# PSUM banks of stage 1's attention moved, and F1's row maximum split in two

## The chip, the cores and the metric

One Trainium2 chip with 8 cores. Every core runs the same program on one of the 8 sequences of the batch, with no traffic between cores. The metric is device time in microseconds of the slowest core.

## What is computed

```python
x = layernorm(x + attn(x))     # x: (8, 4096, 1024); 16 heads of 64, all 4096 x 4096 scores
x = layernorm(x + ffn(x))      # ffn: two layers of the following

def layer(x):                  # local attention with 8 heads of 64, window 512
    q, k, v = split(shift_token(x) @ wqkv)
    q, k = rotary(l2norm(q) * qs, l2norm(k) * ks)
    # query i sees keys j of its own and the previous window, i - 512 <= j <= i
    x = x + softmax(8 * q @ k.T + mask) @ v @ wo
    h = layernorm(shift_token(x)) @ w1 + b1
    a, g = split(h)
    return x + (a * gelu(g)) @ w2 + b2
```

## The kernel before, in words

The program is written as one list of operations, each with an engine and the names of what it reads and writes. From these names it derives the semaphore waits; each engine runs its own operations in the order of the list. PSUM is tracked by bank (`psb`, line 151: 8 banks of 512 f32 columns, bank 0 is columns 0 to 511). PE never waits for itself; the other engines do, so that a DVE operation that needs the result of another DVE operation waits for its end.

**Stage 1** (to about 3760 us) is the 16-head attention, in 8 passes `cp` of 512 tokens. `s1_attention` runs 8 query blocks `qb` of 512 columns, each over 32 key chunks `kc`, for two heads `g` at once. For each `kc`, `emit_S` issues two score matmuls (L520), a warm-up matmul whose result nobody reads (L526), and one exponential of 128x1024 on ACT (L530) into `P2[kc % 2]`. Then `emit_PV(kc - 1)` adds eight matmuls (L545) into two accumulators. At `kc == 1` the tail of the previous `qb` (`emit_tail`: reciprocal, scaling, transposes, copy) stands ahead of PV(0). Scores rotate over three buffers of two banks (2 and 3, 4 and 5, 6 and 7), the accumulators are in banks 0 and 1, and the warm-up writes into the buffer of the next `kc`.

**F1** runs twice, once per layer, and **F2** (the feed-forward part) behind each. F1 goes over 8 windows `w_` of 512 tokens. In a window, `f1_attn_blocks` makes 16 blocks, one for each `hp, qt` (a pair of heads, a tile of 128 queries), numbered 0 to 15 here. A block issues `f1_attn_S` for both heads and then `f1_attn_tail` of the block before, for both heads. In `f1_attn_S` come `nb` score matmuls of 128 columns (L941; `nb` is 5 from window 1 on, and 1 to 4 in window 0), the causal mask as one more matmul (L944), the row maximum on DVE (L951), its scaling (L955), the exponential on ACT (L960) and the window's mask on POOL (L966). In the tail come transposes on PE (L986), their copy on DVE (L990), PV on PE (L1001), a reciprocal on DVE (L1005) and a scaling on ACT (L1009). The five score tiles of one head occupy one whole bank (four tiles) and 128 columns of the next; head 0 has banks 4 and 5, head 1 banks 6 and 7.

Between the blocks stand pieces of the next window's front, two after each block: a cast on POOL (L768) and 12 groups of projection matmuls (L782) after blocks 0 to 6, the norms on DVE and ACT (L820 to L838) after block 7, the rotation on POOL (L867 to L879) and the scaling of K, `kinb`, in 32 operations on DVE (L887) after blocks 8 to 12, and transposes of Q and K (L904) after that. Window 7 has none. Then `f1_back` projects and adds the input, and its 8 output DMAs are issued from ACT's queue.

Of the kernel before, what the change touches and what calls it, by code (L numbers as in the profile page):

```python
# [9 lines left out]
ALU = mybir.AluOpType  # L10
AX = mybir.AxisListType
# [136 lines left out]
def psb(c0, c1):  # L148
    return [f"psbank{i}" for i in range(c0 // 512, (c1 + 511) // 512)]


def build_nc(debug=False):
    nc = bass.Bass("TRN2", target_bir_lowering=False)
    P = Prog(nc)
    op = P.op
# [27 lines left out]
    PS = nc.alloc_psum_tensor("PS", [128, 4096], F32)  # L183
# [3 lines left out]
    IDBF = sba("IDBF", [128, 128], BF16)  # L187
    MTRI = sba("MTRI", [128, 128], BF16)
# [19 lines left out]
    NMX = sba("NMX", [128, 16], F32)  # L208
# [15 lines left out]
    WQ = nxt("WQ", (128, 8 * D), BF16)  # L224
# [277 lines left out]
    def s1_attention(cp):  # L502
# [5 lines left out]
        rVV = f"VVT{cp % 2}"  # L508

        def emit_S(kc, qb):  # L510
            c0 = 1024 * (1 + kc % 3)
            rS = psb(c0, c0 + 1024)
            for g in range(2):
                gb = 64 * g
                lhs = kv[gb:gb + 64, kc * 128:kc * 128 + 128]
                rhs = qv[gb:gb + 64, qb * 512:qb * 512 + 512]
                o_ = PS[:, c0 + g * 512:c0 + g * 512 + 512]
                op("tensor",
                   lambda h, o2=o_, l_=lhs, r_=rhs, gb=gb:
                   h.matmul(o2, l_, r_, start=True, stop=True,  # L520
                            tile_position=(gb, 0)),
                   r=[rK, rQ], w=psb(c0 + g * 512, c0 + g * 512 + 512),
                   tag="S1 S")
            c0w = 1024 * (1 + (kc + 1) % 3)
            op("tensor",
               lambda h, c0w=c0w: h.matmul(PS[:, c0w:c0w + 512], WQ[:, 0:128],  # L526
                                           WQ[:, 0:512], start=True, stop=True),
               r=["WQ"], w=psb(c0w, c0w + 512), tag="S1 warm")
            op("scalar",
               lambda h, d=P2[kc % 2], s=PS[:, c0:c0 + 1024]: h.activation(  # L530
                   d[:], s, AF.Exp, scale=1.0 / 1024.0),
               r=rS, w=[f"P2{kc % 2}"], tag="S1 exp")

        def emit_PV(kc):
            p2 = P2[kc % 2]
            rP = f"P2{kc % 2}"
            for g in range(2):
                ab = 512 * g
                for qs in range(4):
                    lhs = p2[:, g * 512 + qs * 128:g * 512 + qs * 128 + 128]  # L540
                    rhs = vvt[:, g * 2080 + kc * 65:g * 2080 + kc * 65 + 65]
                    op("tensor",
                       lambda h, l_=lhs, r_=rhs, ab=ab, qs=qs,
                              st=(kc == 0 and qs == 0), sp=(kc == 31 and qs == 3):
                       h.matmul(PS[:, ab + qs * 65:ab + qs * 65 + 65], l_, r_,  # L545
                                start=st, stop=sp),
                       r=[rP, rVV], w=psb(ab, ab + 260), tag="S1 PV")

        def emit_tail(qb):
            for g in range(2):  # L550
                ab = 512 * g
                gb = 64 * g
                rA = psb(ab, ab + 260)
                rc = PS[:, ab:ab + 260].rearrange(
# [4 lines left out]
                   r=rA, w=[f"NMXt{g}"], tag="S1 arcp")  # L559
                for qs in range(4):  # L560
# [4 lines left out]
                       r=rA + [f"NMXt{g}"], w=["ATOK"], tag="S1 anrm")  # L565
                for qs in range(4):
# [3 lines left out]
                       r=["ATOK", "IDBF"], w=rA, tag="S1 atr")  # L570
# [4 lines left out]
                   r=rA, w=[f"ANB{cp % 2}"], tag="S1 aev")  # L575
# [155 lines left out]
    def stage_f1(l, x_in, x_out):  # L731
# [185 lines left out]
        def f1_attn_blocks(w_):  # L917
# [5 lines left out]
            def f1_attn_S(hp, qt, g):  # L923
# [9 lines left out]
                for jj, kb in enumerate(range(kb_lo, kb_hi + 1)):  # L933
                    ksl = (kb // 4) % 3
                    rhs = KT2[ksl][gb:gb + 64,
                                   hp * 512 + (kb % 4) * 128:
                                   hp * 512 + (kb % 4) * 128 + 128]
                    o_ = spsum[:, jj * 128:jj * 128 + 128]
                    op("tensor", lambda h, o2=o_, l_=lhs, r_=rhs,
                              sp=(kb != kb_hi):  # L940
                       h.matmul(o2, l_, r_, start=True, stop=sp),  # L941
                       r=[rQ2, f"KT2_{ksl}"], w=rS, tag="F1 S")
                o_ = spsum[:, (nb - 1) * 128:(nb - 1) * 128 + 128]
                op("tensor", lambda h, o2=o_: h.matmul(  # L944
                    o2, IDBF[:], MTRI[:], start=False, stop=True),
                   r=["IDBF", "MTRI"], w=rS, tag="F1 mask")
                hh = 2 * hp + g
                g32 = qt * 8 + hh
                pbuf = PB[g + 2 * (qt % 2)]
                rPB = f"PB{g + 2 * (qt % 2)}"  # L950
                op("vector", lambda h, s2=spsum, nb=nb, g=g: h.reduce_max(  # L951
                    NMX[:, g:g + 1], s2[:, 0:nb * 128], axis=AX.X,
                    negate=True),
                   r=rS, w=[f"NMXr{g}"], tag="F1 max")
                op("vector", lambda h, g=g, g32=g32: h.tensor_tensor(  # L955
                    NMX[:, 2 + g:3 + g], NMX[:, g:g + 1],
                    inb[:, g32:g32 + 1], ALU.mult),
                   r=[f"NMXr{g}", rI], w=[f"NMXs{g}"], tag="F1 mxs")
                op("scalar", lambda h, d=pbuf, s2=spsum, nb=nb, g=g,
                             g32=g32: h.activation(  # L960
                    d[:, 0:nb * 128], s2[:, 0:nb * 128], AF.Exp,
# [434 lines left out]
```

How the kernel before makes its waits and increments, by code:

```python
                def run(handle):  # L132
                    for rw, emitf, (sem, n), tag in final[eng]:
                        for (wsem, val) in rw:
                            handle.wait_ge(wsem, val)
                        emitf(handle).then_inc(sem, n)
                    if eng in dsem:
                        handle.wait_ge(dsem[eng], 16 * self.dseq[eng])
```

## Time and profile before

| | us |
|---|---|
| runs | 10511.43 and 10639.69, median 10575.56 |
| profiled execution | 10516.67 |
| its span, slowest core | 10515.1 |
| spans of the 8 cores | 10457.1 to 10515.1 |

Busy shares of the span: PE 65%, weight loads 38%, DVE 30%, ACT 30%, POOL 9%. The granted clock of PE is 0.76 in the mean.

A busy time counts the instructions of one engine. A timeline row gives the start in us from the span's begin, the length, the engine, the line and the operands, and in brackets how long the engine was idle before, and what ended that. The chain of waits is followed back from the end; what is not on it can be delayed without harm, to some extent. PEclk is the mean of the clock granted to PE in a stretch, as a share of 2.4 GHz; it has two levels, 1.0 and 0.5.

### The profile page before, as it was taken

The numbers are of one execution on the slowest core, as the hardware profiler recorded it, in microseconds if no ns is written. First come the engines' busy times: TensorE is split into PE (matmuls) and PEld (weight loads), VectorE is DVE, ScalarE is ACT, GpSimd is POOL, SyncE is SP. The second block draws the span as 40 slices with busy tenths as digits, with TensorE's granted clock in tenths as the row PEclk, the third lists the DMA queues.
The fourth block names the chain that finished last, engine by engine and source line by source line (L and its number), as shares of the span: only waits on it lengthen the run. The fifth ranks groups of instructions, "written<-read, shape, count | busy, mean of one in ns | idle before, by whom it ended". The sixth has DMA issues, their size and how long they took to land.

```text
span 10515.1 us, 155479 instructions; the slowest of 8 cores (10457.1 to 10515.1 us)
## 1 busy us (share of the span) xinstructions
PE 6872.0 (65%) x55296; PEld 4028.0 (38%) x55296; DVE 3137.7 (30%) x7206; ACT 3201.4 (30%) x4193; POOL 928.7 (9%) x1830
## 2 busy tenths in 40 slices
PE   6877878787787734454435888855445542888863
PEld 3433434333343312222214666632222222666650
DVE  1112021221202124334422333323443431333336
ACT  3563836447383512122211111102222220111110
POOL 1000000000000012112200000011311110000000
PEclk9988989888898865565557888876556656888885
DMA  2000000000000020100041000020001023000023
GB/s 50 17 9 25 1 25 4 23 18 8 25 1 17 9 57 25 49 25 25 25 87 26 27 30 25 25 59 25 25 29 45 25 50 56 30 25 25 25 72 137
DMA packets 191709, 337.52 MB, mean 32 GB/s; under 512 B 15504, under 2 KB 81040, under 8 KB 187876
## 3 DMA queue, kind: packets, MB, share of 16 engines
q1 hardware_dynamic: 97096, 159.69, 5.1%
q0 software_dynamic: 20128, 67.17, 3.4%
q10 hardware_dynamic: 73728, 100.70, 2.6%
q8 instruction: 459, 7.52, 0.3%
q14 instruction: 298, 2.44, 0.1%
HBM read 277.24 MB, written 100.66 MB: 36 GB/s over the span
## 4 chain that ended last, share of the span: by engine, by line
PE 46%; DVE 19%; ACT 11%; DMA 10%; issue 9%; POOL 4%; another core or an unknown queue 1%; DVEq 1%; ACTq 0%; POOLq 0%; SPq 0%
ACT P L530 9%; PE PS L1212 6%; PE PS L1217 6%; PE PS L1249 5%; PE PS L782 5%; PE PS L545 4%; PE PS L520 3%; PE PS L526 3%; DVE NMX L951 3%; PE PS L441 2%; DVE PTB L990 2%; DMA xD<-X2T 2%; DMA W2S<-w 2%; PE PS L1001 2%
## 5 line engine op out<-in xcount | busy, mean ns | idle before, releaser
L530 ACT ACTIVATE P<-PS 128x1024 bf16<-128x1024 f32 x2048 | 2014.5, 1023 | 731.5 <-PE PS L520 390.7
L1212 PE MATMUL PS<-H2B,W1S 128*128 128x256 bf16 x5632 | 1244.0, 273 | 53.3 <-DVE H2B L1190 26.8
L1217 PE MATMUL PS<-H2B,W1S 128*128 128x256 bf16 x5632 | 1242.0, 273 | 0.0
L545 PE MATMUL PS<-VVT,P 128*128 128x65 bf16 x16384 | 888.9, 199 | 365.9 <-ACT P L530 263.8
L545 PEld LDWEIGHTS PS<-VVT,P 128*128 128x128 bf16 x16384 | 699.9, 101 | 799.7 <-issue 726.4
L1249 PE MATMUL PS<-ACTB,W2S 128*128 128x256 bf16 (+1 forms) x5632 | 805.5, 306 | 188.2 <-DVE X3T L1254 185.3
L1001 PE MATMUL PS<-VRING,PTB 128*128 128x65 bf16 x2400 | 202.0, 228 | 1064.8 <-DVE PTB L990 1064.8
L960 ACT ACTIVATE PB<-PS,NMX,INB 128x640 bf16<-128x640 f32 (+4 forms) x512 | 434.7, 851 | 1357.3 <-DVE NMX L955 798.3
L520 PE MATMUL PS<-QV,KV 64*128 64x512 bf16 x4096 | 847.0, 410 | 0.0
L526 PE MATMUL PS<-WQ 128*128 128x512 bf16 x2048 | 842.3, 411 | 0.0
L1249 PEld LDWEIGHTS PS<-ACTB,W2S 128*128 128x128 bf16 (+1 forms) x5632 | 590.3, 109 | 417.6 <-issue 282.6
L556 DVE RECIPROCAL NMX<-PS 128x4 f32<-128x4 f32 x128 | 22.2, 173 | 2204.7 <-PE PS L545 2204.7
L782 PE MATMUL PS<-WQKV,HT 128*128 128x512 bf16 x1536 | 496.4, 494 | 229.4 <-POOL HT L768 229.1
L1228 DVE SCALAR_TENSOR_TENSOR ACTB<-PS,B1A,GTMP 128x256 bf16<-128x256 f32 x704 | 340.1, 483 | 959.8 <-PE PS L1212 747.4
L951 DVE TENSOR_REDUCE NMX<-PS 128x1 f32<-128x640 f32 (+4 forms) x512 | 399.2, 780 | 698.1 <-PE PS L944 649.2
L1212 PEld LDWEIGHTS PS<-H2B,W1S 128*128 128x128 bf16 x5632 | 552.4, 98 | 139.0 <-issue 74.1
L1221 ACT ACTIVATE GTMP<-PS,B1G 128x256 f32<-128x256 f32 x704 | 333.7, 474 | 861.1 <-PE PS L1212 731.9
L1001 PEld LDWEIGHTS PS<-VRING,PTB 128*128 128x128 bf16 x2400 | 137.7, 116 | 1170.2 <-issue 1170.2
L1217 PEld LDWEIGHTS PS<-H2B,W1S 128*128 128x128 bf16 x5632 | 552.6, 98 | 73.7 <-issue 5.3
L526 PEld LDWEIGHTS PS<-WQ 128*128 128x128 bf16 x2048 | 198.0, 97 | 509.7 <-issue 509.7
L1221 ACT ACT_TABLE_LOAD x32 | 41.1, 1283 | 1085.2 <-PE PS L1217 1085.2
L782 PEld LDWEIGHTS PS<-WQKV,HT 128*128 128x128 bf16 x1536 | 180.6, 122 | 496.5 <-issue 418.2
(163 smaller groups left out, 7602.7 us busy)
## 6 DMA issues: line engine op xcount, KB each, us to landing
W1S<-w POOLq DMA_DIRECT2D x2, 10920.0 KB, 76.8
XCs<-xT SPq DMA_DIRECT2D x8, 2048.0 KB
XRs<-xT SPq DMA_DIRECT2D x64, 256.0 KB
xA<-X1Ts ACTq DMA_DIRECT2D x64, 256.0 KB, 2.4
XR<-xA SPq DMA_DIRECT2D x64, 256.0 KB
xB<-X2T ACTq DMA_DIRECT2D x64, 256.0 KB, 3.2
xC<-X3T ACTq DMA_DIRECT2D x128, 128.0 KB, 1.7
XR<-xC SPq DMA_DIRECT2D x64, 256.0 KB
```

Source lines behind the costliest of these rows:

```text
L520: h.matmul(o2, l_, r_, start=True, stop=True, tile_position=(gb, 0)),
L526: lambda h, c0w=c0w: h.matmul(PS[:, c0w:c0w + 512], WQ[:, 0:128], WQ[:, 0:512], start=True, stop=True),
L530: lambda h, d=P2[kc % 2], s=PS[:, c0:c0 + 1024]: h.activation(d[:], s, AF.Exp, scale=1.0 / 1024.0),
L545: h.matmul(PS[:, ab + qs * 65:ab + qs * 65 + 65], l_, r_, start=st, stop=sp),
L782: h.matmul(o_, l_, r_, start=st, stop=sp),
L951: op("vector", lambda h, s2=spsum, nb=nb, g=g: h.reduce_max(NMX[:, g:g + 1], s2[:, 0:nb * 128], axis=AX.X, negate=True), r=rS, w=[f"NMXr{g ...
L960: g32=g32: h.activation(d[:, 0:nb * 128], s2[:, 0:nb * 128], AF.Exp, bias=NMX[:, 2 + g:3 + g], scale=inb[:, g32:g32 + 1]),
L1001: h.matmul(o2, d[:, jj * 128:jj * 128 + 128], r_, start=st, stop=sp),
L1212: h.matmul(pa[0:M, :], l_, r_, start=st, stop=sp),
L1217: h.matmul(pg[0:M, :], l_, r_, start=st, stop=sp),
L1221: op("scalar", lambda h, M=M, j=j, l=l, pg=pg: h.activation(GTMP[0:M, 256 * (j % 2):256 * (j % 2) + 256], pg[0:M, :], AF.Gelu, bias=SM[l][ ...
L1249: h.matmul(pw, l_, r_, start=st, stop=sp),
```

## The change

In stage 1 the score buffers become two (banks 4 and 5, 6 and 7), the accumulators (`ab` in `emit_PV` and `emit_tail`) go to banks 1 and 3, and the warm-up matmul to bank 0. In F1 each score matmul names only the bank that it writes. Where `nb` is 5, the row maximum is taken in two parts: over the first 512 columns (`maxA`, placed after the fourth score matmul) and over the last 128 (`maxB`); a third operation takes the larger (`maxC`). As `maxC` does not negate, the scaling becomes a `scalar_tensor_tensor` with a factor of -1. For smaller `nb` the maximum and the scaling stay.

```diff
         def emit_S(kc, qb):
-            c0 = 1024 * (1 + kc % 3)
+            c0 = 2048 + (kc % 2) * 1024
...
-            c0w = 1024 * (1 + (kc + 1) % 3)
             op("tensor",
-               lambda h, c0w=c0w: h.matmul(PS[:, c0w:c0w + 512], WQ[:, 0:128],
-                                           WQ[:, 0:512], start=True, stop=True),
-               r=["WQ"], w=psb(c0w, c0w + 512), tag="S1 warm")
+               lambda h: h.matmul(PS[:, 0:512], WQ[:, 0:128], WQ[:, 0:512],
+                                  start=True, stop=True),
+               r=["WQ"], w=psb(0, 512), tag="S1 warm")
...
-                ab = 512 * g
+                ab = 512 + 1024 * g
...
-                       r=[rQ2, f"KT2_{ksl}"], w=rS, tag="F1 S")
+                       r=[rQ2, f"KT2_{ksl}"],
+                       w=psb(sc0 + jj * 128, sc0 + jj * 128 + 128),
+                       tag="F1 S")
+                    if jj == 3 and nb == 5:
+                        op("vector", lambda h, s2=spsum, g=g: h.reduce_max(
+                            NMX[:, 6 + g:7 + g], s2[:, 0:512], axis=AX.X),
+                           r=psb(sc0, sc0 + 512), w=[f"NMXa{g}"],
+                           tag="F1 maxA")
...
-                   r=["IDBF", "MTRI"], w=rS, tag="F1 mask")
+                   r=["IDBF", "MTRI"],
+                   w=psb(sc0 + (nb - 1) * 128, sc0 + nb * 128), tag="F1 mask")
...
+                if nb == 5:
+                    op("vector", lambda h, s2=spsum, g=g: h.reduce_max(
+                        NMX[:, 10 + g:11 + g], s2[:, 512:640], axis=AX.X),
+                       r=psb(sc0 + 512, sc0 + 640), w=[f"NMXb{g}"],
+                       tag="F1 maxB")
+                    op("vector", lambda h, g=g: h.tensor_tensor(
+                        NMX[:, g:g + 1], NMX[:, 6 + g:7 + g],
+                        NMX[:, 10 + g:11 + g], ALU.max),
+                       r=[f"NMXa{g}", f"NMXb{g}"], w=[f"NMXr{g}"],
+                       tag="F1 maxC")
+                    op("vector", lambda h, g=g, g32=g32:
+                       h.scalar_tensor_tensor(
+                           NMX[:, 2 + g:3 + g], NMX[:, g:g + 1], -1.0,
+                           inb[:, g32:g32 + 1], ALU.mult, ALU.mult),
+                       r=[f"NMXr{g}", rI], w=[f"NMXs{g}"], tag="F1 mxs")
+                else:
...
```

## Rows read from the trace of the kernel before

**Rows 1.** Table by stretch: length, busy us of PE, PEld, DVE, ACT, POOL; clock, DMA.

```profile
470.00:3760.00 3290.00, 2539.14 (x23742) 1237.01 (x23742) 662.90 (x1517) 1772.11 (x1808) 63.58 (x98) 0.86 0.06 18
3760.00:5200.00 1440.00, 702.06 (x4493) 363.69 (x4493) 547.52 (x1290) 313.99 (x559) 330.12 (x636) 0.60 0.10 30
```

**Rows 2.** Timeline of ACT in stage 1, behind a tail: start, length, instruction, idle before.

```profile
1203.75 1.02 ACT L530 ACTIVATE P<-PS 128x1024 bf16<-128x1024 f32 x1 [0.50 <-PE PS L520]
1205.12 28.04 ACT L530 ACTIVATE P<-PS 128x1024 bf16<-128x1024 f32 x27 [0.35 <-PE PS L520]
```

**Rows 3.** Chain that ended last, in order of time, one block of F1 with projections.

```profile
4688.52 0.38 PE PS L941 x5
4689.18 0.83 DVE NMX L951
4690.28 0.84 DVE NMX L951
4691.38 0.50 DVE PTB L990
...
4693.78 4.85 PE PS L782 x16
```

**Rows 4.** Timeline of a like block in window 3 of layer 0, PE and DVE.

```profile
4503.24 0.45 PE L941 MATMUL PS<-KT,QT 64*128 64x128 bf16 x5
...
4503.62 0.23 PE L944 MATMUL PS<-MTRI,IDBF 128*128 128x128 bf16 x1
...
4503.96 0.82 DVE L951 TENSOR_REDUCE NMX<-PS 128x1 f32<-128x640 f32 x1 [5.43 <-PE PS L944]
...
4504.95 0.16 DVE L955 TENSOR_TENSOR NMX<-NMX,INB 128x1 f32<-128x1 f32 x1 [0.17 <-DVE NMX L951]
4505.06 0.82 DVE L951 TENSOR_REDUCE NMX<-PS 128x1 f32<-128x640 f32 x1
```

**Rows 5.** Groups by shape, DVE, window 0: busy us, mean ns, idle before.

```profile
L951 DVE TENSOR_REDUCE NMX<-PS 128x1 f32<-128x512 f32 x8 | 5.5, 689 | 8.6 <-PE PS L944 6.2 <-PE PS L941 2.4
...
L951 DVE TENSOR_REDUCE NMX<-PS 128x1 f32<-128x128 f32 x8 | 2.3, 283 | 6.9 <-PE PS L944 6.9
```

**Rows 6.** Timeline of DVE in window 3: two dependent instructions of the norms.

```profile
4538.56 2.27 DVE L820 TENSOR_TENSOR QR<-QF 128x2048 bf16<-128x2048 f32 x1
4540.94 2.29 DVE L823 TENSOR_REDUCE STATC<-QR 128x32 f32<-128x2048 bf16 x1
```

**Rows 7.** Timeline of PE in window 7 of layer 0, a block without projections.

```profile
5321.10 0.71 PE L941 MATMUL PS<-KT,QT 64*128 64x128 bf16 x5
...
5321.74 0.29 PE L944 MATMUL PS<-MTRI,IDBF 128*128 128x128 bf16 x1
```

**Rows 8.** Table by stretch, L955 alone, blocks 8 to 12 of window 3.

```profile
4550.00:4589.00 39.00, 4.43 (x10) 0.50 0.00 1
```

**Rows 9.** Timeline of DVE in the same blocks, and what it waits for.

```profile
4565.54 0.67 DVE L955 TENSOR_TENSOR NMX<-NMX,INB 128x1 f32<-128x1 f32 x1 [0.17 <-DVE NMX L951]
...
4578.56 0.57 DVE L955 TENSOR_TENSOR NMX<-NMX,INB 128x1 f32<-128x1 f32 x1 [0.17 <-DVE NMX L951]
...
4589.66 1.29 DVE L887 TENSOR_SCALAR KHB<-KHB,INB 128x64 bf16<-128x64 bf16 x4 [7.50 <-POOL KHB L879]
```

**Rows 10.** Timeline of POOL beside them: the mask (L966) in its queue.

```profile
4567.10 0.56 POOL L966 TENSOR_SCALAR_AFFINE_SELECT PB<-PB 128x128 bf16<-128x128 bf16 x2
...
4581.60 0.54 POOL L966 TENSOR_SCALAR_AFFINE_SELECT PB<-PB 128x128 bf16<-128x128 bf16 x2
```

**Rows 11.** Timeline of DVE and ACT at block 0 of window 4.

```profile
4661.40 0.16 DVE L955 TENSOR_TENSOR NMX<-NMX,INB 128x1 f32<-128x1 f32 x1
...
4666.27 1.66 ACT L960 ACTIVATE PB<-PS,NMX,INB 128x640 bf16<-128x640 f32 x2 [37.80 <-DMA xB<-X2T]
```

**Rows 12.** Table by stretch, as rows 1, of the block of rows 4.

```profile
4503.20:4508.20 5.00, 2.13 (x31) 1.53 (x31) 3.01 (x7) 2.67 (x4) 0.58 (x2) 1.00 0.00 0
4508.20:4511.70 3.50, 3.50 (x15) 1.34 (x15) 0.17 (x1) 0.49 (x2) 0.00 (x0) 0.58 0.00 0
```

More of the change, by code:

```diff
@@ L550, in emit_tail @@
             for g in range(2):
-                ab = 512 * g
+                ab = 512 + 1024 * g
                 gb = 64 * g
@@ L950, in f1_attn_S @@
                 rPB = f"PB{g + 2 * (qt % 2)}"
[L951 to L958, printed above, removed]
+                if nb == 5:
[14 more added lines that the diff above has]
+                else:
+                    op("vector", lambda h, s2=spsum, nb=nb, g=g: h.reduce_max(
+                        NMX[:, g:g + 1], s2[:, 0:nb * 128], axis=AX.X,
+                        negate=True),
+                       r=rS, w=[f"NMXr{g}"], tag="F1 max")
+                    op("vector", lambda h, g=g, g32=g32: h.tensor_tensor(
+                        NMX[:, 2 + g:3 + g], NMX[:, g:g + 1],
+                        inb[:, g32:g32 + 1], ALU.mult),
+                       r=[f"NMXr{g}", rI], w=[f"NMXs{g}"], tag="F1 mxs")
                 op("scalar", lambda h, d=pbuf, s2=spsum, nb=nb, g=g,
```

## The prediction

> **What bounds the kernel now.** First the busy times stage by stage [rows 1]. Stage 1 (attention with 16 heads) keeps PE busy for 2539 of 3290 us and ACT for 1772. The first of the two F1 stages is different: of 1440 us PE is busy for 702, DVE 548, ACT 314, POOL 330, and the second is built alike. No engine is near full there, so F1 is bound by the latency of a chain across engines.
>
> In stage 1 the exponentials on ACT [rows 2] run without a gap at full clock: 27 in 28.04 us, 1.04 us each. Behind each tail there are a few slower iterations, with 0.50 us of idle ACT each, while PE is the limit. Either way each iteration is bound by ACT or PE instructions whose number and size the change leaves alone.
>
> In F1 the chain that ended last [rows 3] shows one block (both heads of one `hp, qt`) as: score matmuls, maximum of head 0, maximum of head 1, copy of the transposed probabilities (L990), then back to PE and 4.85 us of projection matmuls (L782). So two heads' row maxima stand one after the other on the path, because `f1_attn_S` queues both on DVE ahead of the copy for which PE waits. The timeline of such a block [rows 4] gives the price of one head on DVE: maximum starts at 4503.96, scaling at 4504.95, the next head's maximum at 4505.06, which is 1.10 us. Of it 0.82 is the reduction, 0.17 the wait for its result (4503.96 + 0.82 to 4504.95), 0.11 the scaling until the next instruction starts.
>
> **The change part by part.**
>
> *Stage 1, PSUM banks.* Nothing is added or removed; only columns of PSUM move. Score buffers go from three to two, which would cost if PE ran further ahead than two. It doesn't: the scores of `kc+1` stand behind PV(`kc-1`) in PE's order, and that has already waited for exp(`kc-1`), the last reader of the buffer they now reuse. The warm-up matmul loses its only dependency on ACT, exp(`kc-2`), which an earlier PV had also waited for. The tail still reads and frees its two accumulators before PV(0). So I cost this part at 0; what covers it is program order. Bounds: behind each of the 64 tails some 4 iterations run 0.5 us longer [rows 2]; one such iteration more or fewer per tail is 64 x 0.5 = 32 us either way.
>
> *F1, what is added.* Only blocks with `nb == 5`, that is windows 1 to 7 of 8, in both layers: 2 x 7 x 16 = 224 blocks, 448 heads. In each head the 640-column maximum becomes a 512-column one (maxA), a 128-column one (maxB), a combination (maxC) and the scaling, now with the sign. Window 0 shows the sizes [rows 5]: 0.689 us for 512 columns, 0.283 for 128. Together 0.97 against 0.82: a second fixed part. The head now costs: maxA 0.69, less 0.05 since an independent successor starts that much before an end (4504.95 + 0.16 against 4505.06 in [rows 4]): 0.64. MaxB 0.28 and the 0.17 wait for a reduction: 0.45. MaxC is like today's scaling, 0.16, plus the 0.11 that a dependent instruction waits behind a tensor_tensor (4538.56 + 2.27 to 4540.94, [rows 6]): 0.27. The scaling 0.11 until the next starts. Sum 1.47, or 0.37 more than 1.10; per block 0.74.
>
> The combining and the scalar form of the scaling are not in the trace. Below, both dependent waits are 0.11, the shorter of the two seen: 0.62 per block. Above, both are 0.17: 0.86. I take 0.74, since after a reduction the row shows 0.17 and after a tensor_tensor 0.11. That maxC and the new scaling cost less than today's scaling, for some reason no row shows, is rival A.
>
> A rule speaks against splitting: the Trainium skill, VectorE: DVE Perf Modes, section "The TRN2 errata — SBUF-src ops pay a fixed extra latency per instruction", says that many small tiles pay a fixed part each. The trace agrees in kind (0.97 against 0.82). Its table, 120 cycles plus columns from PSUM and 58 plus columns in SBUF at 0.96 GHz, gives an estimate of 0.185 us more per head (0.124 for the split, 0.061 for maxC) if dependent instructions don't wait, and the sum below would be about 40 us.
>
> *F1, what is gained.* MaxA needs only the first four score matmuls, so it may start two matmuls earlier. At full clock five scores are issued in 0.38 us (4503.24 to 4503.62, [rows 4]): 2 x 0.076 = 0.15. At half clock 0.64 us [rows 7]: 0.26. That helps head 0 alone; head 1's scores are finished while DVE is still on head 0. The finer dependencies on banks free PE from nothing, since its scores wait for the previous exponential, done long before.
>
> *Where it lies, per window 1 to 6 of a layer.* Block 0: hidden; its exponentials stand behind output DMAs on ACT's queue (scaling done at 4661.56, exponential at 4666.27, [rows 11]), 4.7 us of cover. Blocks 1 to 7: 7 x (0.74 - 0.15) = 4.1. Block 8 follows the norms directly on DVE, with no early start: 0.74. Blocks 9 to 12 lie beside the rotation on POOL, whose queue runs without a gap and ends in KHB, for which DVE waits 7.50 us [rows 9]. The scaling is slowed there from 0.16 to 0.44 us ([rows 8]: 4.43 us for 10), and maxC probably with it, so a block takes 0.74 - 0.26 + 2 x 0.28 = 1.05 more. But POOL is held only where its mask (L966, in the same queue) waits for the exponential. The pair at 4567.10 [rows 10] follows the scaling's end (4565.54 + 0.67) and an exponential of 0.83 us (two in 1.66, [rows 11]) almost directly; that at 4581.60 has 1.6 us in hand (4578.56 + 0.57 + 0.83). Hidden entirely it is 0, passed on entirely 4.2; I take 2.0. Block 13 follows kinb on DVE: 0.74. Blocks 14 and 15: 2 x 0.48 = 1.0. Sum 8.6 us, times 12 windows 103. Window 7 has no projection: block 0 covered, 15 x 0.48 = 7.2, twice: 14.
>
> *Sum:* 103 + 14 = +117 us. The profiled execution took 10516.67 us (span 10515.1), so 10634. It lies near the faster of the two runs shown (10511.43); the median of 10575.56 is 59 above it, and a run like the other would come out that much higher. With the low prices (0.62 per block, 1.0 for blocks 9 to 12) it is 12 x 6.3 + 30 x 0.36 = +86, with the high ones (0.86, and 4.2) 12 x 12.1 + 30 x 0.60 = +163.
>
> **The rivals.**
>
> *A. The short instructions are nearly free.* If maxB adds only its columns (0.82 - 0.69 = 0.13, so the split costs nothing) and maxC only the 0.11 to the next start, a block costs 0.22 less the early start, 0.07 at full clock and nothing at half: about +10 us in all, 10527. The table of the Trainium skill's VectorE page named above would give about 10557. Against this rival: the fixed parts and the 0.17 wait stand in rows of the same shape. Chance 0.10.
>
> *B. Not slower: the clock stretch leaves the projections.* In a projection block PE has clock 1.00 while it mostly waits (4503.2 to 4508.2), and 0.58 in the 3.5 us in which it is fully busy [rows 12]. Of the two levels, 2.4 and 1.2 GHz, that is 2.9 us at the lower one, and 1.5 us lost per block. A longer wait shifts block against clock. If the slow stretch falls on the attention part, the scores take 0.26 us longer (0.64 against 0.38, [rows 4, 7]) and the 20 transposes and PV matmuls of two heads about 0.05 each at most, as a score does (0.128 against 0.076), so between 0.2 and 1.2 of the 1.5 comes back, say 0.7; in 6 blocks x 12 windows = 72 that is -50, and 10584. If it left all 72 blocks, -108, and 10526: only from there on is the kernel not slower. For it: the blocks repeat so evenly that a shift must change the pattern. Against: a longer idle time is no reason for fewer slow stretches. Chance 0.13.
>
> *C. More of the projection at 1.2 GHz.* If the longer wait doubles the slow stretch, the same 1.5 us x 72 come on top: +108, 10742, slower by 2.1%. For it: blocks 8 to 12, where PE waits most, run at 0.50 throughout [rows 8]. Against: the matmuls after the wait would have to stay at 1.2 GHz to their end. Chance 0.12.
>
> *D. Stage 1 gains from the banks.* Only if PE or ACT now stall on a shared bank; exponentials back to back at 1.04 us leave no room for over 2%. Chance 0.03.
>
> **How the numbers follow.** The forecast, the DVE chain longer by 86 to 163 us, has chance 0.62: 10603 to 10680. Its time of 10634 I put at 10640, since the profiled run is close to the fastest shown. A range of 10540 to 10750 leaves out A, the far end of B, D and the upper half of C, less than 2 in 10. A change of about 2%, 210 us, can be told from none: faster 0.03 (D), slower 0.14 (C and the highest prices with it), the same 0.83.
>
> **What would show it.** Stage 1's span the same within 32 us, its exponentials still 1.04 us apart. In F1: maxA starting 0.15 to 0.26 us before today's place; maxA 0.69, maxB 0.28; from maxA of head 0 to maxA of head 1 about 1.47; projection blocks longer by 0.6, those of window 7 by 0.5; KHB later by about 2 us more than its block 8. F1 about 58 us longer per layer, F2 as before. The forecast is wrong if DVE issues dependent instructions with shorter waits (A), or if the slow stretch of the projection blocks grows or goes elsewhere (B, C).

## The result

| | before | after |
|---|---|---|
| median of the runs, us | 10715.72 (42 runs, 10488.61 to 10914.47) | 10785.23 (43 runs, 10579.58 to 10971.42) |
| profiled execution, us | 10516.67 | 10601.28 |
| span of core 0, us | 10483.7 | 10562.8 |

The change makes the kernel slower by 0.9%: the ratio is 1.0089, with a 95% interval of 1.0054 to 1.0124. That is 95 us on the median of before (0.0089 x 10715.72), with bounds of 58 and 133. In most executions of either kernel the cores of one die show a lower granted clock than those of the other and the time is some 2% longer, so that the medians lie well above the two runs shown ahead of the prediction; the ratio leaves such executions out. The ten shortest runs of before lie between 10488.61 and 10512.10 us, the fourteen shortest of after between 10579.58 and 10612.57; the medians of these two groups differ by 105 us.

Line numbers of the kernel after are shifted: L951 of before is now L945 (`maxA`), L959 (`maxB`) and L963 (`maxC`), the scaling L955 is L969, the copy L990 is L1013, PV L1001 is L1024, the projections L782 are L781.

The table by stretch answers [rows 1]; it is core 0's, whose matmul records are complete (length, busy us of PE, PEld, DVE, ACT, POOL with their counts, clock, DMA):

```profile
470.00:3760.00 3290.00, 2550.35 (x23757) 1239.06 (x23758) 663.89 (x1519) 1773.90 (x1809) 68.53 (x106) 0.86 0.06 19
3760.00:5200.00 1440.00, 692.83 (x4394) 358.36 (x4392) 586.82 (x1626) 306.99 (x548) 309.64 (x599) 0.60 0.09 28
```

Stage 1 is as it was: the same clock, the same busy times, and its last exponential ends at 3588.7 us (3590.5 before). In the F1 stretch DVE has 39 us more and PE, ACT and POOL less, since less of the layer fits into the same 1440 us. ACT behind a tail still shows the pattern of [rows 2]: slow iterations with 0.50 us of idle time, then 27 in 28.04 us.

```profile
1200.96 1.02 ACT L529 ACTIVATE P<-PS 128x1024 bf16<-128x1024 f32 x1 [0.50 <-PE PS L520]
1202.35 28.04 ACT L529 ACTIVATE P<-PS 128x1024 bf16<-128x1024 f32 x27 [0.37 <-PE PS L520]
```

The groups of DVE (busy us, mean ns of one, idle before) show the new price list. The two reductions take 688 and 280 ns, as in window 0 of before [rows 5].

```profile
L945 DVE TENSOR_REDUCE NMX<-PS 128x1 f32<-128x512 f32 x448 | 308.3, 688 | 583.0 <-PE PS L940 560.8 <-PE PS L950 20.1 <-issue 0.6
...
L959 DVE TENSOR_REDUCE NMX<-PS 128x1 f32<-128x128 f32 x448 | 125.5, 280 | 0.0
...
L963 DVE TENSOR_TENSOR NMX<-NMX 128x1 f32<-128x1 f32 x448 | 111.2, 248 | 47.5 <-DVE NMX L959 0.9
...
L969 DVE SCALAR_TENSOR_TENSOR NMX<-NMX,INB 128x1 f32<-128x1 f32 x448 | 94.8, 212 | 74.9 <-DVE NMX L963 67.1
```

And this is the timeline of DVE in a block with projections, the counterpart of [rows 4]:

```profile
4506.35 0.69 DVE L945 TENSOR_REDUCE NMX<-PS 128x1 f32<-128x512 f32 x1 [5.22 <-PE PS L940]
4506.96 0.28 DVE L959 TENSOR_REDUCE NMX<-PS 128x1 f32<-128x128 f32 x1
4507.35 0.16 DVE L963 TENSOR_TENSOR NMX<-NMX 128x1 f32<-128x1 f32 x1
4507.68 0.16 DVE L969 SCALAR_TENSOR_TENSOR NMX<-NMX,INB 128x1 f32<-128x1 f32 x1 [0.17 <-DVE NMX L963]
4507.78 0.69 DVE L945 TENSOR_REDUCE NMX<-PS 128x1 f32<-128x512 f32 x1
...
4509.23 0.48 DVE L1013 COPY PTB<-PS 128x640 bf16<-128x640 bf16 x1
```

From `maxA` of head 0 to `maxA` of head 1 it is 1.43 us (4506.35 to 4507.78), where a head took 1.10. `maxA` now waits for a score matmul (L940) and no longer for the mask. The copy for which PE waits starts 2.88 us after the first maximum. What PE waits for that copy in the whole execution is its largest wait, first before and then after (us in total, times, longest; slowest core of each):

```profile
PE PS L1001 <- DVE PTB L990: 1064.8, 512, 21.4
```

```profile
PE PS L1024 <- DVE PTB L1013: 1156.1, 512, 21.4
```

Measured from one window's first block to the next window's, windows 1 to 6 take 214.3 us where they took 206.5 (means over both layers on core 0; over all eight cores 214.5 and 206.1), and a block of window 7 takes 6.29 us for 5.96 (its usual length; block 0 varies). That makes 12 x 7.8 + 2 x 15 x 0.33 = 104 us. The time from the first residual of a layer's F1 to its 64th grows by 48.3 us in the first layer (1398.1 to 1446.4) and 51.2 in the second (1385.8 to 1437.0), 99.5 together. The whole span of core 0 grows by 79; the other 20 us less lie in stages that the change leaves alone, and of which single ones differ by about 10 us from run to run.

Split by what a block with projections does (means over blocks 1 to 6 of windows 1 to 6 of both layers, 72 blocks on core 0, from the start times in the trace):

| us | before | after |
|---|---|---|
| first score matmul to first maximum | 0.76 | 0.53 |
| first maximum to the copy | 2.23 | 2.90 |
| copy to the first PV | 0.64 | 0.63 |
| both PV | 1.61 | 1.65 |
| start of the first projection matmul to the end of the last | 4.89 | 5.08 |
| whole block (the next scores start shortly before that end) | 10.12 | 10.77 |

The early start gives 0.23 back, and the two heads on DVE take 0.67 more. The projections, whose number is the same, take more too: on the six cores whose matmul records are complete it is 4.82 to 4.96 us before (4.86 to 4.99 in e1 below) and 5.01 to 5.08 after, 0.16 more in the mean.

### The profile page after: what moved, and what is told of

Same layout as the page of the kernel before. It is cut to its first block, busy times and chain, and to the rows that moved or that the text cites. A ratio compares the mean times of both kernels' runs of the same rounds, so it can differ in the third digit from the quotient of the medians.

```text
span 10599.7 us, 156764 instructions; the slowest of 8 cores (10553.7 to 10599.7 us)
## 1 busy us (share of the span) xinstructions
PE 6750.9 (64%) x54762; PEld 4035.1 (38%) x55296; DVE 3263.3 (31%) x8102; ACT 3195.9 (30%) x4193; POOL 930.3 (9%) x1830
## 4 chain that ended last, share of the span: by engine, by line
PE 43%; DVE 19%; ACT 14%; issue 10%; DMA 9%; POOL 2%; another core or an unknown queue 1%; DVEq 1%; ACTq 0%; POOLq 0%; SPq 0%
ACT P L529 12%; PE PS L1235 6%; PE PS L1240 6%; PE PS L1272 5%; PE PS L781 5%; PE PS L544 3%; PE PS L520 3%; DVE PTB L1013 2%; PE PS L441 2%; PE PS L940 2%; PE PS L1024 2%; PE PS L525 2%; DMA xD<-X2T 2%; DVE ATOK L560 1%
## 5 line engine op out<-in xcount | busy, mean ns | idle before, releaser
L1024 PE MATMUL PS<-VRING,PTB 128*128 128x65 bf16 x2400 | 204.8, 230 | 1156.1 <-DVE PTB L1013 1156.1
L525 PE MATMUL PS<-WQ 128*128 128x512 bf16 x1632 | 669.6, 410 | 0.0
L781 PE MATMUL PS<-WQKV,HT 128*128 128x512 bf16 x1464 | 490.2, 499 | 243.1 <-POOL HT L767 229.9
L1024 PEld LDWEIGHTS PS<-VRING,PTB 128*128 128x128 bf16 x2400 | 139.5, 117 | 1262.9 <-issue 1262.9
L945 DVE TENSOR_REDUCE NMX<-PS 128x1 f32<-128x512 f32 x448 | 308.3, 688 | 583.0 <-PE PS L940 560.8
L781 PEld LDWEIGHTS PS<-WQKV,HT 128*128 128x128 bf16 x1536 | 183.6, 124 | 504.0 <-issue 431.5
```

The lines of the kernel that those rows point to most:

```text
L525: lambda h: h.matmul(PS[:, 0:512], WQ[:, 0:128], WQ[:, 0:512], start=True, stop=True),
L781: h.matmul(o_, l_, r_, start=st, stop=sp),
L1024: h.matmul(o2, d[:, jj * 128:jj * 128 + 128], r_, start=st, stop=sp),
```

## The experiments

A window is given as the mean of windows 1 to 6 of both layers on core 0 of the profiled execution (core 4 for e4); cores of one execution agree within 1 to 3 us, and e11 and e12, two executions of one kernel, differ by 0.8. It is 206.5 us before and 214.3 after. Window 7 is given from its first score matmul to its last residual, as the median over all cores and both layers: 128.4 before and 133.3 after (readings on one core, as in the expectations, differ from it by 1 to 2 us). A difference of 1 us in the windows is 12 us in the time. The medians are of few runs (one to six, for before seven or eight) and vary by 100 us and more, so that the verdicts go by the windows; before took 10638.76 on the chip of e1 to e4, 10708.16 on that of e5 to e8, and 10629.04 on that of e9 to e11.

| run | windows 1 to 6 | window 7 | median of its runs |
|---|---|---|---|
| e1, banks of stage 1 only | 205.4 | 128.1 | 10715.48 |
| e2, split only | 214.8 | 133.1 | 10732.05 |
| e3, one more operation | 214.8 | 137.4 | 10860.62 |
| e4, split, combination fused | 206.5 | 127.9 | 10662.06 |
| e5, tail's copies first | 189.4 | 125.8 | 10449.06 |
| e6, the same with the split | 198.8 | 131.1 | 10532.24 |
| e7, first 512 columns only | 199.5 | 118.8 | 10384.91 |
| e8, scaling by pointer | 207.5 | 128.4 | 10652.23 |
| e9, whole tail before the scores | 184.8 | 143.5 | 10378.12 |
| e10, the same with the split | 192.7 | 149.3 | 10488.72 |
| e11, PV between the heads | 181.3 | 129.8 | 10179.97 |
| e12, the same once more, on another chip | 182.1 | 130.0 | 10546.72 |

**Which half of the change costs anything?** e1 takes only the part in stage 1:

```diff
-            c0 = 1024 * (1 + kc % 3)
+            c0 = 2048 + (kc % 2) * 1024
...
-                ab = 512 * g
+                ab = 512 + 1024 * g
```

> Only the PSUM banks of stage 1 are moved; F1 is that of before. Theory (the loss lies in F1's chain on DVE): ratio 1.000, last exponential of stage 1 at about 3605 us as before, windows of F1 207 us. Rival (the banks cost part of it): stage 1 longer by 20 to 90 us, ratio 1.002 to 1.009.

e2 takes only the part in F1 (`maxA`, `maxB`, `maxC`, the scaling and the finer banks), and leaves stage 1 as before.

> Only F1's row maximum is split; stage 1 is that of before. Theory: all of the loss, ratio 1.009 to 1.010, windows 1 to 6 at about 215 us and window 7 at about 132.6, as in the changed kernel. Rival (banks): less than half of it.

With e1, stage 1's last exponential ends at 3594.3 us (before 3590.5) and the windows of F1 are as before. With e2 the windows are as after. The timed ratio of e2, 1.0145 with an interval of 0.9869 to 1.042, settles nothing by itself; the windows do. The banks cost nothing, and all of the loss is in the split.

**Is it the reduction or the dependent operation?** e3 keeps the one reduction of 640 columns and puts one useless operation behind it:

```diff
+                if nb == 5:
+                    op("vector", lambda h, g=g: h.tensor_tensor(
+                        NMX[:, g:g + 1], NMX[:, g:g + 1],
+                        NMX[:, g:g + 1], ALU.max),
+                       r=[f"NMXr{g}"], w=[f"NMXr{g}"], tag="F1 more")
```

> The kernel before with one more dependent operation per head, the maximum of the unsplit result with itself, in the same 448 heads. Theory (what counts is the time a head holds DVE, whatever the operations): a head goes from 1.10 to about 1.40 us, a block gets 0.6 us longer with no earlier start, windows 1 to 6 longer by 7 to 8 us, ratio about 1.010. Rival (the loss comes from the second read of PSUM or from the finer waits): ratio below 1.003.

Timeline of DVE in a block with projections of this kernel (L956 is the added operation, L960 the scaling):

```profile
4493.03 0.82 DVE L951 TENSOR_REDUCE NMX<-PS 128x1 f32<-128x640 f32 x1 [15.22 <-PE PS L944]
4493.96 0.16 DVE L956 TENSOR_TENSOR NMX<-NMX 128x1 f32<-128x1 f32 x1
4494.29 0.16 DVE L960 TENSOR_TENSOR NMX<-NMX,INB 128x1 f32<-128x1 f32 x1 [0.17 <-DVE NMX L956]
4494.40 0.82 DVE L951 TENSOR_REDUCE NMX<-PS 128x1 f32<-128x640 f32 x1
```

A head takes 1.37 us, and the windows grow by 8.3 (9.3 over all eight cores): one operation on 128x1 elements, busy for 0.16 us, costs as much as the whole change. It has no early start to set against it.

e4 keeps the split and takes the extra operation away. Both maxima are negated, and one `tensor_scalar` takes the smaller and scales it:

```diff
+                    op("vector", lambda h, g=g, g32=g32: h.tensor_scalar(
+                        NMX[:, 2 + g:3 + g], NMX[:, 10 + g:11 + g],
+                        NMX[:, 6 + g:7 + g], inb[:, g32:g32 + 1],
+                        ALU.min, ALU.mult),
+                       r=[f"NMXa{g}", f"NMXb{g}", rI], w=[f"NMXs{g}"],
...
```

> The split kept, with maxA and maxB negated, but combination and scaling in one tensor_scalar (minimum with a pointer, then times a pointer); stage 1 is that of before. Theory: a head holds DVE for about 1.17 us against 1.10, the earlier start of 0.15 to 0.26 takes that back, windows 206 to 208 us, ratio 0.998 to 1.002. Rival (the split itself costs): windows 210 us or more, ratio over 1.004.

```profile
4459.90 0.69 DVE L946 TENSOR_REDUCE NMX<-PS 128x1 f32<-128x512 f32 x1 [4.85 <-PE PS L941]
4460.51 0.28 DVE L961 TENSOR_REDUCE NMX<-PS 128x1 f32<-128x128 f32 x1
4460.97 0.27 DVE L966 TENSOR_SCALAR NMX<-NMX,INB 128x1 f32<-128x1 f32 x1 [0.18 <-DVE NMX L961]
4461.16 0.68 DVE L946 TENSOR_REDUCE NMX<-PS 128x1 f32<-128x512 f32 x1
```

The head takes 1.26 us, 0.16 over before, and two heads 0.32; the early start gives 0.23 of it back, and on core 4 the windows are those of before. Over all eight cores they are 207.6 in the mean for 206.1, so 1.4 us of after's 8.3 remain. The split alone ends about even, and what after loses is the fourth operation: 1.43 against 1.26.

**How much is in the length of this chain?** e7 takes the maximum over the first 512 columns alone and leaves the last 128 out of it:

```diff
+                    if jj == 3 and nb == 5:
+                        op("vector", lambda h, s2=spsum, g=g: h.reduce_max(
+                            NMX[:, 6 + g:7 + g], s2[:, 0:512], axis=AX.X,
+                            negate=True),
...
+                if nb == 5:
+                    op("vector", lambda h, g=g, g32=g32: h.tensor_tensor(
+                        NMX[:, 2 + g:3 + g], NMX[:, 6 + g:7 + g],
+                        inb[:, g32:g32 + 1], ALU.mult),
...
```

> The split without maxB and maxC: the shift is the maximum of the first 512 columns alone, so the last 128 columns are left out of the maximum (the softmax is the same up to rounding, since a shift cancels). The order is that of before. Theory: a head holds DVE for 0.97 us and starts 0.15 to 0.26 earlier, a block is 0.4 to 0.5 shorter, windows 1 to 6 at about 201 to 202 us, window 7 at about 120. Rival (the early start gains nothing): 203 to 204, and 123.

The windows fall by 7.0, more than expected. In the blocks with projections the first maximum starts as early as after (0.23 gained), and from there to the copy it is 1.97 us instead of 2.23. That makes 0.5, but a block is 0.8 us shorter: the projections take 4.63 us instead of 4.89 (4.63 to 4.69 on the six cores with complete records). The group of projection matmuls shows it over the whole execution; core 0 of before, of after and of e7, in this order (busy us, mean ns, idle before):

```profile
L782 PE MATMUL PS<-WQKV,HT 128*128 128x512 bf16 x1536 | 495.8, 494 | 224.0 <-POOL HT L768 223.5 <-ACT OW L1009 0.5
```

```profile
L781 PE MATMUL PS<-WQKV,HT 128*128 128x512 bf16 x1536 | 509.0, 504 | 224.6 <-POOL HT L767 224.1 <-ACT OW L1032 0.5
```

```profile
L782 PE MATMUL PS<-WQKV,HT 128*128 128x512 bf16 x1536 | 476.8, 479 | 227.4 <-POOL HT L768 226.9 <-ACT OW L1024 0.5
```

The same 1536 matmuls take longer where PE has waited longer before them. From a block's first score to its first PV it is 3.13 us in e7, 3.63 before and 4.06 after. On the six cores with complete records the group takes 477 to 484 us in e7, 490 to 508 in before and e1, and 504 to 510 in after and e2. The granted clock goes along: over blocks 1 to 6 of windows 1 to 6 of both layers its mean is, on these cores, 0.824 to 0.834 in e7, 0.785 to 0.808 in before and e1, and 0.760 to 0.777 in after and e2.

**Is the scaling's slowness beside POOL worth anything?** e8 gives before's scaling one factor by pointer, so that it reads one tensor from SBUF and not two:

```diff
-                op("vector", lambda h, g=g, g32=g32: h.tensor_tensor(
+                op("vector", lambda h, g=g, g32=g32: h.tensor_scalar(
                     NMX[:, 2 + g:3 + g], NMX[:, g:g + 1],
-                    inb[:, g32:g32 + 1], ALU.mult),
+                    inb[:, g32:g32 + 1], None, ALU.mult),
```

> The kernel before with the scaling (L955) as tensor_scalar with a pointer in place of a tensor_tensor of two SBUF operands. Theory (the operation is slowed beside POOL's rotation only by its second SBUF operand): its mean in blocks 8 to 12 falls from 0.44 to 0.16 us, windows shorter by 0 to 2 us since POOL holds that stretch. Rival (any DVE operation in SBUF is slowed there): mean stays at 0.4.

The table of L955 alone beside the rotation (busy us and count, clock) and the wait behind it:

```profile
4530.00:4569.00 39.00, 2.14 (x10) 0.50 0.00 1
```

```profile
4569.44 1.28 DVE L887 TENSOR_SCALAR KHB<-KHB,INB 128x64 bf16<-128x64 bf16 x4 [10.00 <-POOL KHB L879]
```

One scaling takes 0.21 us there, and elsewhere too, where the `tensor_tensor` of before took 0.44 in the mean beside the rotation [rows 8] and 0.16 elsewhere [rows 4]. So the slowing is gone, and the mean is 0.21, not the expected 0.16. Blocks 9 to 11 are 0.7 us shorter each and block 12 by 0.3, and DVE then waits 10.00 us for KHB instead of 7.50 [rows 9]: POOL's queue sets the end of this part, so the windows stay.

**Does the price depend on the order of the blocks?** The theory was that the maxima cost time only because they stand on DVE ahead of the copy for which PE waits. e5 gives the tail of the block before precedence: its transposes and copies, then the scores of both heads, then its PV.

```diff
+                        pend = state["pend"]
+                        if pend is not None:
+                            f1_attn_tail(pend[0], pend[1], 0, 0)
+                            f1_attn_tail(pend[0], pend[1], 1, 0)
                         f1_attn_S(hp, qt, 0)
                         f1_attn_S(hp, qt, 1)
-                        if state["pend"] is not None:
...
+                        if pend is not None:
+                            f1_attn_tail(pend[0], pend[1], 0, 1)
+                            f1_attn_tail(pend[0], pend[1], 1, 1)
```

(The last two arguments are the head and the part: 0 is transposes and copy, 1 is PV, reciprocal and scaling.)

> The kernel before, unsplit, but in each block the transposes and copies of the block before are issued ahead of the scores, so that DVE's queue has both copies ahead of the maxima and PE needs no result of them before the next block. Theory (PE waits for the copy behind two maxima, 2.1 us in a projection block): blocks 1 to 7 go from 10.3 to about 8 us, windows 1 to 6 to about 186 us, window 7 to about 117, ratio 0.970 to 0.980. Rival (PE's own work or another wait takes its place): windows 200 us or more.

e6 is e5 with the split of e2.

> The order of e5 with the split maximum of the changed kernel in F1; stage 1 is that of before. Theory (the split costs only where PE waits for the maxima): windows 1 to 6 longer than in e5 by 2 to 4 us, not by the 8.5 that it costs in the order of before; window 7 longer by 4 to 8. Rival (the split costs its time anywhere): 8 us per window as before.

The windows fall by 17.1 (20 expected), and window 7 by 3 instead of 10. What holds window 7 there was not followed up. The theory fell with e6: the split costs 9.4 us per window, not 2 to 4. The waits of PE show where it comes back: in e5 the transposes wait for ACT's output scaling (L1011, which frees the bank they write to) 147.5 us in all, in e6 (L1035) 383.4.

```profile
PE PS L987 <- ACT OW L1011: 147.5, 58, 3.9
```

```profile
PE PS L1011 <- ACT OW L1035: 383.4, 117, 4.6
```

That scaling needs the reciprocals, and these now stand on DVE behind both maxima. The chain had only found another way to PE. e9 moves all of the tail, reciprocals too, ahead of the scores, and e10 is e9 with the split:

```diff
+                        if pend is not None:
+                            f1_attn_tail(pend[0], pend[1], 0, 0)
+                            f1_attn_tail(pend[0], pend[1], 1, 0)
+                        if pend is not None:
+                            f1_attn_tail(pend[0], pend[1], 0, 1)
+                            f1_attn_tail(pend[0], pend[1], 1, 1)
                         f1_attn_S(hp, qt, 0)
```

> Unsplit; in each block the whole tail of the block before (transposes, copies, PV, reciprocals) is issued ahead of the scores, so that DVE's queue has the reciprocals ahead of the maxima too. Theory (in e5 and e6 PE waited for the maxima through the reciprocal behind them and the bank that it frees): no projection matmul waits for a maximum, windows 1 to 6 at 184 to 188 us; window 7, where the next transposes wait for the exponential, gets longer than in e5 (125), 127 to 133. Rival (another wait): windows as in e5, 189.5.

> The order of e9 with the split maximum of the changed kernel. Theory (the split costs only where PE comes to wait for the maxima): windows 1 to 6 longer than in e9 by 1 to 4 us (the blocks beside POOL and those without projections), window 7 by 6 to 9. Rival (it costs its time in any order): 8 to 9 us per window, as in the other two orders.

In e9 windows 1 to 6 fall to 184.8 as expected, but window 7 is 143.5 us, 15 longer than before (127 to 133 were expected). And the split costs 7.9 per window once more, not 1 to 4. A block of window 7 in e10 tells why:

```profile
5183.93 0.69 DVE L946 TENSOR_REDUCE NMX<-PS 128x1 f32<-128x512 f32 x1 [0.30 <-PE PS L941]
...
5185.36 0.69 DVE L946 TENSOR_REDUCE NMX<-PS 128x1 f32<-128x512 f32 x1
...
5187.03 0.88 ACT L984 ACTIVATE PB<-PS,NMX,INB 128x640 bf16<-128x640 f32 x1 [0.58 <-DVE NMX L970]
...
5188.04 0.29 POOL L990 TENSOR_SCALAR_AFFINE_SELECT PB<-PB 128x128 bf16<-128x128 bf16 x1 [1.17 <-ACT PB L984]
...
5188.78 0.69 PE L1011 MATMUL PS<-IDBF,PB 128*128 128x128 bf16 x5 [0.86 <-DVE PTB L1015]
...
5190.58 0.71 PE L941 MATMUL PS<-KT,QT 64*128 64x128 bf16 x5
...
5191.29 0.69 DVE L946 TENSOR_REDUCE NMX<-PS 128x1 f32<-128x512 f32 x1 [0.30 <-PE PS L941]
```

Both maxima, the exponential of head 1, its mask, its transposes, PV and the next scores now form one loop of 7.36 us (5183.93 to 5191.29). The bracket at the transposes (L1011) names DVE's copy, but it is the mask that they wait for: in six blocks of window 7 they start 0.36 to 0.53 us behind its end in e9 as in e10, and in e9 up to 0.46 us before that copy ends.

In the blocks with projections the same shows in the chain that ended last. In e9 it runs over PE and the copies (and once a cast on ACT) in blocks 2 to 4 of window 3, and no maximum is on it. In e10 it runs, in block 1 of that window, over the maxima of both heads, the exponential of head 1 (L984) and what stands behind it in ACT's queue, to the transposes; first e9, then e10 (start, length, what):

```profile
4402.44 3.45 PE PS L782 x16
...
4405.91 0.56 PE PS L987 x7
4406.48 0.48 DVE PTB L991
```

```profile
4407.58 0.29 DVE NMX L960
...
4409.01 0.29 DVE NMX L960
...
4410.07 0.04 ACT PB L984
...
4411.32 0.61 ACT VRING L797
4412.07 0.56 PE PS L1011 x7
```

So in all three orders tried the maxima of both heads stand in a loop that closes over PE, once by the copy, once by the reciprocal, once by the exponential, and the split costs 8.3 (e2), 9.4 and 7.9 us per window.

**An order that shortens the loop.** e11 puts PV and the reciprocals of the block before between the two heads:

```diff
                         f1_attn_S(hp, qt, 0)
+                        if pend is not None:
+                            f1_attn_tail(pend[0], pend[1], 0, 1)
+                            f1_attn_tail(pend[0], pend[1], 1, 1)
                         f1_attn_S(hp, qt, 1)
```

> Unsplit; transposes and copies ahead of the scores, PV and reciprocals of the block before between the two heads' scores. Expected by the theory: reciprocals wait for one maximum only (1.1 us), which hides behind projection matmuls; windows 1 to 6 at 184 to 189 us, window 7 at 122 to 126. Rival (a maximum ahead of the reciprocal costs its time): windows 2 to 4 us above e9.

The execution took 10179.97 us, 0.968 of before's profiled one; its windows are 25.2 us shorter. Timeline of PE and DVE in a block with projections:

```profile
4406.58 0.72 PE L987 MATMUL PS<-IDBF,PB 128*128 128x128 bf16 x10 [0.82 <-ACT VRING L797]
4407.13 0.89 DVE L991 COPY PTB<-PS 128x640 bf16<-128x640 bf16 x2 [3.34 <-PE PS L987]
4407.23 0.45 PE L941 MATMUL PS<-KT,QT 64*128 64x128 bf16 x5
...
4407.77 0.71 PE L1003 MATMUL PS<-VRING,PTB 128*128 128x65 bf16 x10
4407.95 0.82 DVE L951 TENSOR_REDUCE NMX<-PS 128x1 f32<-128x640 f32 x1
...
4408.86 3.62 PE L782 MATMUL PS<-WQKV,HT 128*128 128x512 bf16 x16
```

DVE's copies come before the maxima. The maximum of head 0 runs beside PV and the scores of head 1, that of head 1 (not shown) under the projections, which take 3.62 us for 16 matmuls instead of some 4.9. The windows are better than expected (184 to 189); window 7, at 129.8 us, is longer than before and not the expected 122 to 126. The table by stretch over six blocks with projections (blocks 1 to 6 of window 3, first layer; columns as above) of before, after and e11 shows the same:

```profile
4471.34:4532.76 61.42, 44.14 (x283) 20.98 (x281) 19.07 (x48) 20.86 (x36) 3.50 (x12) 0.81 0.00 1
```

```profile
4483.68:4548.64 64.96, 44.09 (x277) 21.54 (x281) 21.83 (x72) 20.81 (x36) 3.51 (x12) 0.79 0.00 1
```

```profile
4400.99:4439.78 38.79, 32.87 (x281) 18.55 (x280) 18.12 (x50) 19.48 (x35) 3.51 (x12) 1.00 0.00 1
```

The granted clock is 0.81 before, 0.79 after and 1.00 in e11, where PE is busy for 33 of 39 us. This stretch of e11 is one of its best: over windows 1 to 6 of both layers the mean is 0.945 to 0.975 by core. e12 is e11 once more, timed in three rounds.

> The kernel of the run before it once more, now timed against the kernel before in three rounds. If its gain is what its windows showed (181.3 us for 206.5 in windows 1 to 6, so 25.2 x 12 = 302, and nothing certain in window 7, 129 for 127.3): 302 to 320 us below the kernel before, a ratio of 0.969 to 0.972 against a time of some 10,500 to 10,700. If part of the one look was a favourable execution: 0.975 to 0.985.

Its median is 10546.72 us (six runs, 10305.83 to 10616.38), that of before on the same chip 10790.60 (10490.57 to 10947.98): 244 us less, 0.977. This order is faster than both kernels of this case. The medians say 2.3%, without an interval, and the two profiled executions 3.2%. The shortest spans of core 0 are 10142.3 us in e12 and 10454.4 in before, 312 us or 3.0% apart, which is about what the windows give. The split in this order was not run, so whether it costs anything there is not known.

## Why the prediction was right and where it was wrong

**The time was wrong, by its base.** 10640 was given, with 10540 to 10750 around it, and 10785 came out. The step that failed is the one headed *Sum*: "The profiled execution took 10516.67 us", and to this the 117 us were added; then "Its time of 10634 I put at 10640, since the profiled run is close to the fastest shown". That remark is true, and it speaks the other way: a base close to the fastest of two is low. Over 42 runs before takes 10715.72 in the median, 199 us above it; with that as the base the same 117 us give 10833, 48 above the median of after. The same step names the other run (10639.69, 128 us above the first) and says that a run like it would come out that much higher, but the range took no term from it: its upper end comes from the prices and from rival C alone. The other run plus 117 is 10757, already above the range's end. The spread of the base was larger than the whole effect forecast.

**The difference was right.** Forecast +117, with +86 and +163 by the low and high prices; measured +95 by the ratio (58 to 133), 104 by the windows, +85 between the two profiled executions. "Within 2%" holds. That the sum comes out so near is in part luck: the two heads on DVE were put too high (0.74 for 0.66 per block), the early start too low (0.15 for 0.23), and longer projections (0.16) were not in the sum at all. By its parts, per window 1 to 6 (core 0):

| blocks | forecast | measured |
|---|---|---|
| 0 | 0 | -0.1 |
| 1 to 7 | 4.1 | 4.7 |
| 8 | 0.74 | 0.69 |
| 9 to 12 | 2.0 | 3.1 |
| 13 | 0.74 | -0.85 |
| 14 to the next window | 1.0 | 0.2 |
| sum | 8.6 | 7.8 |
| window 7, per block | 0.48 | 0.33 |

*The head on DVE:* 1.47 forecast, 1.43 measured. The two gaps were set the wrong way round, which leaves their sum as it was: 0.11 behind the reduction `maxB` (4506.96 + 0.28 to 4507.35) and 0.17 behind `maxC`. The 0.04 less is in `maxA`: the next operation starts 0.08 before its end, not 0.05. Two heads cost 0.66 to 0.67, not 0.74.

*The early start* was priced too low: 0.23 at full clock instead of 0.15. The forecast took the two matmuls that `maxA` no longer waits for, the fifth score and the mask, at the mean spacing of 0.076. But the mask ends 0.16 behind the last score ([rows 4]: 4503.62 + 0.23 against 4503.24 + 0.45), and the scores are 0.06 apart: together 0.22. At half clock [rows 7] give 0.22 and 0.11 in the same way, and e9 and e10 measure it: in a block of window 7 the first maximum starts 1.04 and 0.71 us after the first score, so 0.33 in place of 0.26; and 0.66 less 0.33 is the 0.33 that a block of window 7 lost.

*Blocks 1 to 7:* 0.67 less 0.23 is 0.44 per block, and 0.67 was measured. Most of the rest, 0.16, is in the projections, at a mean granted clock of 0.77 in place of 0.80 (see e7). That is rival C in a small size: the group of projection matmuls grew by 13 us on core 0 (495.8 to 509.0), not by 108.

*Blocks 9 to 13:* right in kind. `maxC` is slowed beside the rotation as the scaling was, to 4.31 us for ten (0.43 each), with single ones far above. DVE in block 11 and at KHB, in the window of [rows 9]:

```profile
4588.77 1.15 DVE L963 TENSOR_TENSOR NMX<-NMX 128x1 f32<-128x1 f32 x1
4590.09 0.45 DVE L969 SCALAR_TENSOR_TENSOR NMX<-NMX,INB 128x1 f32<-128x1 f32 x1 [0.17 <-DVE NMX L963]
...
4608.59 3.38 DVE L886 TENSOR_SCALAR KHB<-KHB,INB 128x64 bf16<-128x64 bf16 x10 [6.54 <-POOL KHB L878]
```

The wait for KHB is 6.54 us in place of 7.50 [rows 9], so part of the delay disappears in it. The two lines of the table do not divide as the forecast did, since a block is counted there from its first score, and block 13's comes some 6 to 8 us ahead of KHB. Counted to KHB, the sign that the forecast named, it comes 2.3 us later behind the start of block 8 (53.7 for 51.5, means on core 0), of which block 8 itself has 0.7: 1.6 where 2.0 was forecast. From KHB to block 14 it is 0.65 more (18.36 for 17.71), where 0.74 was. Together that is 2.2 us; the forecast had 2.7.

*Block 0* is covered, as said: `exp` still starts behind the output DMAs. *Blocks 14 and 15* and what follows take 0.2 more on core 0 and 0.7 in the mean of all cores, not 1.0; 0.7 is twice the 0.33 of a block of window 7.

*Stage 1:* cost 0, as forecast, by e1. With it goes rival D.

**Rival A** (short instructions nearly free) is out: e3 charges 8.3 us per window for one of them. The Trainium skill, VectorE: DVE Perf Modes, section "The TRN2 errata — SBUF-src ops pay a fixed extra latency per instruction", is right that many small tiles pay a fixed part each. By the estimate from its table the sum would have been about +40, and the measured +95 to +104 decides against that size. In the chain an added operation costs its 0.16 us and the wait for it (0.27 in e3, 0.33 in after), not the 0.061 estimated from the table. **Rival B** (the slow clock stretch leaves the projections) did not occur: the granted clock fell, from 0.81 to 0.79 in the stretch shown with e11. It did occur in e11, by another order of the work: the projection group falls there from 495.8 to 393.5 us on core 0, 102 us.

```profile
L782 PE MATMUL PS<-WQKV,HT 128*128 128x512 bf16 x1536 | 393.5, 414 | 263.8 <-POOL HT L768 222.5 <-ACT OW L1011 41.1
```

## What to carry to other kernels

Price a small operation by what it adds between two starts on the chain that closes over the waiting engine: here 128x1 elements, busy for 0.16 us, cost 0.27 to 0.33 with their wait, times two heads and 224 blocks, whichever way the chain got back to PE in the three orders tried. Split a reduction only if the combination can ride on an operation that is there anyway (e4: 0 to 1.4 us per window; after: 8), and look first whether the chain can be moved under other work (e11: about 300 us in the windows). And a forecast of a time is two forecasts, of the difference and of the base: where the runs shown differ by more than the effect, the range has to carry that spread.

## What the runs showed of the hardware

A DVE operation on 128x1 elements with two SBUF tensors (L963) takes 0.16 us by itself, but 0.43 in the mean and up to 1.15 beside POOL's rotation; the pointer form of e8 takes 0.21 in both places. The Trainium skill, SBUF — State Buffer, section "Who interferes with whom", says that a DVE instruction with two SBUF inputs contends with a GpSimd instruction that reads SBUF, and one with at most one input, outside the two-port modes, does not; these numbers agree.

The wait for a dependent operation on DVE is not set by the kind of its producer: behind the same `maxC` the scaling starts 0.17 us after its end in one block (4507.35 + 0.16 to 4507.68) and 0.10 after it in block 0 of window 4 (4681.93 + 0.16 to 4682.19).

What PE waits was paid for twice here. Between e7 and after the time from a block's first score to its first PV differs by 0.93 us and the projections behind it by 0.3 to 0.45. The mean granted clock over such blocks is 0.824 to 0.834 in e7, 0.760 to 0.776 in after and 0.945 to 0.975 in e11, where the maxima run beside PE's work. That the wait is what lowers the clock was not tested by itself.
